# Another order of loads, normalisation and weight preparation in the opening of a gated cross-attention and expert kernel

## The edit

x and the context of the first batch are loaded ahead of all weights. The two gate vectors and the output bias are loaded by ScalarE's queue instead of SyncE's, at the head of its program. The two transfers that fill the tail rows of `qs` and `ks` are issued by ScalarE after its weight steps, not by SyncE ahead of `rounds`. VectorE applies the first normalisation before the low parts of the weights, and skips it inside `rounds`. GpSimd makes the tails ahead of the reciprocal deviation, and waits for the bias only where it first uses it.

```diff
-            load_weights("wq")
             load(0)
-            for n in ("wk", "wv", "wo"):
+            for n in ("wq", "wk", "wv", "wo"):
                 load_weights(n)
             sp.dma_start(gw_raw[:, :], g["gate_w"]).then_inc(w_loaded["gate_w"], 16)
-            sp.dma_start(bo_rep[:, :], g["bo"].partition_broadcast(P)).then_inc(gates_loaded, 16)
-            sp.dma_start(gates[:, 0:1], g["g_xattn"].partition_broadcast(P)).then_inc(gates_loaded, 16)
-            sp.dma_start(gates[:, 1:2], g["g_ffn"].partition_broadcast(P)).then_inc(gates_loaded, 16)
-            sp.wait_ge(tails_made, 6)
-            for n, to, first in (("q", qs, ROWS), ("k", ks, STACK)):
-                dst = to[first:P, :, :, :].rearrange("p g h (j c) -> p (g h j) c", c=P)
-                sp.dma_start(dst, tail_of[n][first:P, :].unsqueeze(1).broadcast_to(
-                    [P - first, GROUPS * GH * NT, P])).then_inc(tails, 16)
             rounds(sp, piece)
...
         @block.scalar
         def _(act):
+            act.dma_start(gates[:, 0:1], g["g_xattn"].partition_broadcast(P)).then_inc(gates_loaded, 16)
+            act.dma_start(gates[:, 1:2], g["g_ffn"].partition_broadcast(P)).then_inc(gates_loaded, 16)
+            act.dma_start(bo_rep[:, :], g["bo"].partition_broadcast(P)).then_inc(gates_loaded, 16)
             act.wait_ge(gates_loaded, 48)
             nc.scalar.activation(tanh_g[:, :], gates[:, :], ACT.Tanh).then_inc(tanh_done, 1)
...
+            act.wait_ge(tails_made, 6)
+            for n, to, first in (("q", qs, ROWS), ("k", ks, STACK)):
+                dst = to[first:P, :, :, :].rearrange("p g h (j c) -> p (g h j) c", c=P)
+                act.dma_start(dst, tail_of[n][first:P, :].unsqueeze(1).broadcast_to(
+                    [P - first, GROUPS * GH * NT, P])).then_inc(tails, 16)
...
             piece(-1, ("ln1", 0, 0))
             piece(-1, ("ln1", 0, 1))
+            piece(-1, ("ln1+", 0, 0))
+            piece(-1, ("ln1+", 0, 1))
             for n, (name, o) in enumerate(order):
...
-            rounds(dve, piece)
+
+            def later(body, p):
+                if p[0] == "ln1+" and isinstance(p[1], int) and p[1] == 0:
+                    return
+                piece(body, p)
+
+            rounds(dve, later)
...
                 elif kind == "res":
                     wait(pool, res_loaded, count(b, 16, 16))
+                    if isinstance(b, int) and b == 0:
+                        pool.wait_ge(bias_done, 1)
...
             pool.wait_ge(consts, CONSTS)
-            piece(-1, ("ln1", 0, 1))
             nc.gpsimd.memset(tail_of["q"][:, :], 1.0).then_inc(tails_made, 1)
...
-            pool.wait_ge(bias_done, 1)
+            piece(-1, ("ln1", 0, 1))
             rounds(pool, piece)
```

## The computation

```python
x = x + tanh(g_xattn[0]) * xattn(layernorm(x), ctx, Wq, Wk, Wv, Wo, bo)   # 16 batches, 512 tokens, 256 wide, 16 heads
x = x + tanh(g_ffn[0]) * ffn(layernorm(x), gate_w, w_gate, w_up, w_down)  # 8 experts, inner 1024

def xattn(x, context, ...):
    q = x @ Wq.T;  k = context @ Wk.T;  v = context @ Wv.T
    scores = where(tril, q @ k.T * SCALE, -inf)        # only the first 512 of the context can be seen
    return softmax(scores) @ v @ Wo.T + bo

def ffn(x, ...):
    gating, idx = top_k(softmax(x @ gate_w.T), 128)    # per batch and expert
    h = silu(x[idx] @ w_gate.T) * (x[idx] @ w_up.T)
    return scatter_add(gating * (h @ w_down.T))
```

## Baseline

| what | before |
|---|---|
| median of 3 runs | 1974.92 us (1974.67 to 1975.9) |
| the profiled execution's own time | 1977.7 us |
| its span | 1975.8 us |
| TensorE busy in the span | 1804.9 us, 91% |
| VectorE, ScalarE, GpSimd busy | 57%, 45%, 44% |
| TensorE busy from 0 to 29 us | 5.15 us |
| TensorE busy from 29 to 56 us | 11.12 us |
| TensorE busy from 56 to 120 us | 55.14 us |
| TensorE busy from 120 to 200 us | 74.36 us |

### Profiler output for the unedited kernel

The page is one execution under the profiler, slowest core; times in us unless marked ns, Lnnn a source line. Parts: engine busy times, 40 slices in busy tenths (PEclk is TensorE's granted clock), DMA queues, the critical chain, the costliest instruction groups (busy, mean ns, idle before and its releaser), DMA issues.

```text
span 1975.8 us, 41867 instructions
## 1 busy us (share of the span) xinstructions
PE 1804.9 (91%) x13478; PEld 1068.9 (54%) x13542; DVE 1135.3 (57%) x2809; ACT 889.4 (45%) x1716; POOL 866.8 (44%) x899
## 2 busy tenths in 40 slices
PE   3799989999999999993799999999999999999997
PEld 1445545555555555552255656566555656566565
DVE  2677878888888888776653343434434343434332
ACT  1255545656555555563233343433434343433332
POOL 4356556665666666545224233242324233242322
PEclk9799999999999999996899999999999999999999
DMA  5755655565655656625666455664545746445322
GB/s 144 148 152 140 159 138 166 157 165 160 167 163 165 164 159 168 146 88 137 148 135 109 83 96 89 123 121 83 100 82 100 138 71 115 91 78 91 54 30 25
DMA packets 382618, 239.33 MB, mean 121 GB/s; under 512 B 264599, under 2 KB 364063, under 8 KB 382495
## 3 DMA queue, kind: packets, MB, share of 16 engines
q1 hardware_dynamic: 357919, 204.15, 42.8%
q0 software_dynamic: 24576, 33.57, 10.6%
HBM read 118.63 MB, written 58.72 MB: 90 GB/s over the span
## 4 chain that ended last, share of the span: by engine, by line
PE 48%; DVE 2%; DMA 1%; issue 1%; POOL 1%; SPq 1%; ACT 0%; POOLq 0%; DVEq 0%
PE bank L1083 11%; PE bank L1082 11%; PE bank L1084 10%; PE bank L1099 6%; PE bank L1098 6%; PE bank L1100 6%; DVE h L1200 0%; DVE h L1203 0%; ACT h L1128 0%; SPq L1009 0%; DMA gate_raw<-in_L_ffn_w_gate 0%; DVE top_at L1150 0%; DVE work L1153 0%; POOL gate_nat L1027 0%; POOL up_nat L1027 0%
## 5 line engine op out<-in xcount | busy, mean ns | idle before, releaser
L1048 POOL DMA_INDIRECT out<-y,row_now x128 | 201.9, 1577 | 606.6 <-ACT y L1135 581.7
L572 ACT ACTIVATE prob<-bank 128x512 f32<-128x512 f32 x640 | 367.3, 598 | 223.1 <-PE bank L461 144.1
L1200 DVE TENSOR_TENSOR h<-bank,silu 128x512 f32<-128x512 f32 x256 | 176.4, 689 | 397.5 <-PE bank L1084 271.2
L438 PE MATMUL bank<-ks,qs 96*128 96x128 bf16 (+3 forms) x1024 | 281.7, 309 | 42.8 <-DMA ks<-k_parts 37.4
L659 DVE CUSTOM_DVE_ANT_0 masked<-bank,causal 128x384 f32<-128x384 f32 (+1 forms) x512 | 298.8, 616 | 35.8 <-PE bank L438 34.6
L1128 ACT ACTIVATE h<-h 128x512 bf16<-128x512 f32 x256 | 161.1, 629 | 348.7 <-DVE h L1200 348.7
L1203 DVE TENSOR_TENSOR h<-h 128x512 bf16<-128x512 f32 x256 | 177.3, 692 | 179.3 <-ACT h L1128 179.3
L1098 PE MATMUL bank<-downT,h 128*128 128x256 bf16 x1024 | 279.1, 273 | 0.0
L1099 PE MATMUL bank<-downT,h 128*128 128x256 bf16 x1024 | 279.1, 273 | 0.0
L1100 PE MATMUL bank<-downT,h 128*128 128x256 bf16 x1024 | 279.1, 273 | 0.0
L1083 PE MATMUL bank<-tokT,gateT 128*128 128x512 bf16 x511 | 194.7, 381 | 34.6 <-DMA tokT<-rows 29.0
(11 more groups left out here) (146 smaller groups left out, 2937.3 us busy)
## 6 DMA issues: line engine op xcount, KB each, us to landing
qs<-q_parts SPq DMA_DIRECT2D x384, 64.0 KB, 2.7
ks<-k_parts SPq DMA_DIRECT2D x384, 64.0 KB, 2.7
q_parts<-q_sb SPq DMA_DIRECT2D x32, 384.0 KB, 3.2
k_parts<-k_sb SPq DMA_DIRECT2D x32, 384.0 KB, 3.2
x_t<-in_x SPq DMA_DIRECT2D x16, 512.0 KB, 3.9
ctx_t<-in_ctx SPq DMA_DIRECT2D x16, 512.0 KB, 4.8
res_t<-in_x SPq DMA_DIRECT2D x16, 512.0 KB, 5.4
out<-x SPq DMA_DIRECT2D x16, 512.0 KB, 3.1
```

Of the source, the lines that this page charges most:

```text
L438: last = nc.tensor.matmul(dst[:, h * w:(h + 1) * w], qs[0:STACK, gr, h0 + h, i * P:(i + 1) * P], ks[0:STACK, gr, h0 + h, 0:w], start=True, ...
L572: nc.scalar.activation(prob[:, gr % 2, h0:h0 + nh, POFF[tiles[0]]:POFF[tiles[0]] + w], sc_bank[SC_BANK[k]][:, 0:nh * w].rearrange("p (h w) ...
L1048: nc.gpsimd.indirect_dma_start(out_rows, bass.IndirectOffsetOnAxis(ap=row_now[:, par, c, s:s + 1], axis=0), y[:, c % 2, s, :], None, compu ...
```

## Measured

Run time stayed within half a per cent, down by 0.29%.

| what | before | with the change |
|---|---|---|
| median, first comparison (10 runs each) | 1974.93 us | 1969.16 us, ratio 0.9971 (0.9961 to 0.998) |
| second comparison (17 and 12 runs) | 1975.42 us | 1971.24 us, ratio 0.9982 (0.9967 to 0.9998) |
| third comparison (17 and 12 runs) | 1974.85 us | 1972.05 us, ratio 0.9987 (0.9974 to 1.0001) |
| span of the first traced execution (its own time) | 1975.8 us (1977.7) | 1967.2 us (1969.04) |

The change makes the kernel faster by 5.8 us in the first comparison (0.29%), where 10.7 were forecast; the range began at 1961.0 and ended at 1968.0 us, so the measured 1969.16 lies outside it. The second and third comparison give 4.2 and 2.8 us.

A forecast was written before the change was run, and what follows sets the result against it. The prediction took a serial opening up to q, then TensorE in attention, as the bound: q 11.0 us earlier, less 0.3 for issuing the fills, gives 1974.9 - 10.7 = 1964.2 us, range 1961.0 to 1968.0.

The forecast's parts named there:

- That TensorE idles for the transposed x at the end of a serial chain: Opening: TensorE idles 9.53 us for the transposed x, behind serial normalisation, split and transposes, and starts q at 29.03.
- That x, loaded alone in front, lands about 1 us earlier: Opening, load of x: about 1 us earlier, so the reciprocal deviation comes at about 8.2 us instead of 9.27.
- That the weights' low parts begin at about 10.4 and end at 17.9, so that q starts at 18.0: Opening, weights: low parts follow the normalisation instead of running 12.34 to 19.76, so q starts 11.0 us earlier.
- That 0.3 us covers ScalarE's issuing of the fills: After q starts: ScalarE issues fills until 21.4, its first q eviction due at 20.8; 0.6 us mostly hidden, 0.3 taken off.
- That a shift of the start reaches the end: Attention behind the opening: bound by TensorE, largest wait 25.1 us for the stacked k, so all 10.7 us reach the end.
- The way to a slower kernel that the forecast named: Fills hold up context transposes and q stores by 11 us, attention waits rise 4 us: 1979 us, slower given chance 0.02.

## Review

### Why the prediction missed: the direction and the mechanism held, the opening gained less than forecast

**Main cause of the gain.** The first normalisation now runs ahead of the weights' low parts, which takes x's normalisation from 19.76 to 9.74 us and its transposes from 24.33 to 14.33, and the two tail fills (the transfers that fill the unused rows of the tiles `qs` and `ks`) no longer stand directly ahead of these transposes. It takes both. With the normalisation's place alone changed the kernel took 1974.41 us against 1976.81 (2.4 us less), as x's transposes needed 7.85 us to issue behind the fills instead of 2.75; with the loads, gate vectors and fills alone moved it took 1983.04, 6.2 us more, as the fills ran beside the same transposes. Together the first comparison gave 1969.16 against 1974.93. The fills need not leave SyncE for this: with the whole change but the fills on SyncE, where their issue began at 7.20 us instead of 11.06, the kernel took 1968.51.

**Main cause of the miss.** The forecast was 10.7 us at the first score product, and all of it at the end. Over three traces of each kernel the first score product came 7.2 us earlier. Of the missing 3.5 us, 1.85 are a later q, because wq and with it the weights' low parts came later than forecast; 1.0 lies between q and the first scores, because the tail fills cost more than the 0.3 allowed; and 0.65 is that the forecast's one trace of the kernel before had a slow opening. The comparisons gave 5.8, 4.2 and 2.8 us at the end; what became of the rest is below.

**That TensorE idles for the transposed x at the end of a serial chain: right.** The 9.5 us wait is gone from TensorE's list, and q started 10.0 us earlier in the first pair of traces, 8.5 us over three traces of each kernel (28.38 to 19.85).

**That x, loaded alone in front, lands about 1 us earlier: wrong.** The statistics began at 6.04, 5.20 and 5.71 us before, and at 6.55, 6.76 and 7.15 with the change: 1.2 us later on average. The DMA rate from 0 to 16 us in 40 slices of 0.4 us, before and then with the change, shows where it went:

```profile
GB/s 0 0 0 0 28 79 223 374 297 292 310 328 348 376 366 330 356 358 356 374 353 194 113 75 23 26 16 0 0 0 0 76 136 134 132 134 132 121 131 133
```

```profile
GB/s 0 0 0 0 0 0 16 82 185 200 317 295 141 47 44 259 361 376 374 387 384 371 348 348 348 351 264 82 15 0 0 0 0 0 0 0 0 0 0 184
```

Before, the loads move at 290 GB/s or more from 2.8 us on. With the change they start 0.8 us later, and between 4.8 and 6 us the rate falls to 44. The kernel with only the normalisation moved does not show it (252 GB/s from 2 to 4 us, against 97 with the change), and the one with only the loads, gate vectors and fills moved does (85). Which part of these does it, two queues filling at once, the one-word gate vectors, or x ahead of wq, was not separated. The late x did not set the time of q, as the late wq was no earlier in any trace.

**That the weights' low parts begin at about 10.4 and end at 17.9, so that q starts at 18.0: wrong, and the largest term.** They began at 11.41, 12.65 and 12.66 us in the three traces of the change, 1.0, 2.25 and 2.26 late, and q was 1.03, 2.26 and 2.27 late. (The forecast's 10.4 and its 7.4 us of low parts add up to 17.8, a slip of 0.1.) The limit was wq: the low parts followed TensorE's first product on it after 1.47, 1.47 and 1.48 us, and in the first trace the late normalisation ended at the same moment (9.74 + 1.67). Without the early normalisation, but with the loads in the new order, they began no earlier than 11.15. wq landed 2.9 us after its issue at 0.81 in the kernel before, and about 8 and 9 us after its issue at 1.87 with the change, where it stands behind x and the context and within the slow start:

```profile
PE bank L398 <- DMA wq_raw<-in_L_xattn_Wq: 11.2, 1, 11.2
```

(Waits of TensorE from 0 to 60 us in the change's second trace.) The gate vectors and the bias, meant to release ScalarE early, let it start at 9.12, 10.61 and 10.59 us, against 11.48, 10.04 and 10.93 before. So the weight work ended no earlier than before (the bias product, which follows it, at 18.60, 19.83 and 19.84, against 19.50, 18.07 and 18.96), and q, which it now releases, started at 19.03, 20.26 and 20.27 instead of the forecast 18.0. The forecast took wq's arrival for granted, though the change moves it from first to third in the queue.

**That 0.3 us covers ScalarE's issuing of the fills: too small.** Issuing both took 5.1, 4.0 and 4.5 us instead of 3.5, and ScalarE took q's first bank right behind it, at 23.93, 24.11 and 24.59 us. In the first trace k also waited 3.01 us for the transposed context, which moved beside the fills. From the start of q to the first scores the change took 27.9, 27.0 and 27.8 us, against a mean of 26.3 before: the term is 1.3 us. With the fill transfers left out altogether the stretch was 25.8 us. The Trainium skill, on the page "DMA: Bandwidth & Descriptors", section "Queues, rings and completion order", says that each DMA engine takes turns between the queues that have work for it, packet by packet. By that rule a fill in another queue slows the transposes but does not hold them. The traces agree that it slows them, but show no advantage over standing behind the fills: x's two transposes landed 3.8 and 8.8 us after issue behind the fills in one queue (first row, normalisation's place alone changed), and 6.0 and 8.2 us beside them in two (second row, loads, gate vectors and fills alone moved), against 3.2 without them.

```profile
DMA to landing us min/median/max: 3.8/6.3/8.8
```

```profile
DMA to landing us min/median/max: 6.0/7.1/8.2
```

**That a shift of the start reaches the end: right for a delay.** With the first loads of `qs` and `ks` held back so that the first scores came 24.1 us later, the median rose by 23.9 us, known to about 3.5. The waits inside attention stayed (for the stacked k from 60 to 880 us, 25.2, 26.6 and 24.2 us with the change, 25.1 before). The way to a slower kernel that the forecast named, the fills holding up the context's transposes by all of the gain, came only in a small part (k waited 3.01 us in one trace, not in the other two). What did make a kernel slower were fills beside x's transposes, when only the loads, gate vectors and fills were moved (6.2 us); in the whole change x's transposes are gone before the fills begin.

**The baseline.** The forecast measured the opening on one trace of the kernel before, with q at 29.03 us. Two more had it at 27.61 and 28.51, so 0.65 us of the forecast gain was the luck of that trace.

**What became of the rest, and what stays open.** Over three traces each the first scores come 7.2 us earlier, while the three comparisons of medians give 5.8, 4.2 and 2.8 us. The traces show no loss behind the first scores: from there to the end they take 1920.2, 1921.2 and 1923.4 us before and 1920.3, 1921.3 and 1913.7 with the change. The intervals of the comparisons (3.9 to 7.7, 0.4 to 6.5, and -0.2 to 5.1 us) are as wide as the gap. The granted clock accounts for the gap as an estimate. In the second comparison the executions of the change had a mean clock of 0.9727 against 0.9742 before, in the third 0.9722 against 0.9742, and within either kernel the time goes with that clock (the change took 1963.85 us at 0.975 and 1977.42 at 0.970). A straight line through all executions of a comparison gives about 2 us for each 0.001 of clock, and at equal clock a change faster by 7.0 and 7.1 us, each to within about 2. By this estimate the opening's 7.2 us do reach the end, and 3 to 4 us of them were lost again to a lower clock in these two comparisons; for the first the clocks of the kernel before are not on record. Whether the change lowers the clock stays open: in the whole change with the fills on SyncE it was 0.9740, against 0.9736 for the kernel before beside it.

### What to carry to other kernels

When a serial opening is shortened, list every input of the product at its end with its own arrival time in the new order: here the transposed x was ready about 10 us earlier, but the weights, pushed behind x and the context, took over as the limit and came no earlier than before. A large transfer that nobody needs for long (the tail fills) costs where it meets a short transfer on the critical path, and moving it and the work it collides with are one change: each half alone was worth 2.4 us or cost 6.2. And take a short opening's durations from more than one execution, since three traces of the same kernel differed by 2.1 us at the first scores. Before looking for a lost microsecond in a trace, compare the granted clocks of the executions.

### What the runs showed of the hardware that was not expected

- Putting a load first in its queue did not make it land sooner: from its issue to the first work on it x took 3.9 to 4.7 us as the second of the loads, and 5.7 to 6.3 us as the first, with small loads in ScalarE's queue beside it (three traces each).
- The two fills, 992 KB in packets of 256 bytes, moved at about 132 GB/s (the last slices of the first DMA row above), the loads of x, context and weights at 344 on average from 2.8 to 8.4 us. The Trainium skill, page "DMA: Bandwidth & Descriptors", section "Specifications", asks for transfers of at least 512 bytes for full rate; the trace agrees in direction only, since the fills also differ from the loads in source and in reaching 32 partitions or fewer, and no run here separates these.
- Issuing a DMA occupies the engine that issues it for a time that depends on what else is under way: the same fill of `ks` took 2.44 us to issue on SyncE before, 2.47 to 3.30 on ScalarE with the change, 1.72 there without the early normalisation, and 6.20 on SyncE directly behind the loads. What sets this time was not separated.
- Executions of one kernel differ in their mean granted clock (0.971 to 0.976 in one comparison of the kernel before), and about 2 us go with each 0.001 of it.
